# Storing the empty-row flags in node order, and dropping ScalarE's re-ordering copy, in a four-layer graph network

## The chip, the cores and the metric

The kernel runs on one core of a Trainium2 chip. The metric is the device time of one execution in microseconds (us), as the median of several runs. TensorE multiplies matrices, VectorE (DVE), ScalarE (ACT) and GpSimd (POOL) work on elements, and SyncE (SP) issues the DMAs. Each engine runs its own list of instructions in order and meets the others only at semaphores.

## What is computed

Four layers act on `x` of 8 batches, 1024 nodes and 64 features: a hypergraph layer, a graph attention, a two-step graph convolution and, last and by far the longest, a graph attention with eight heads of width 128 followed by an output attention. Each is wrapped as `x = x + layer(relu(layernorm(x)))`. The last one is:

```python
def gat_layer(x, graph, W, b):
    h = x @ W
    s = jnp.einsum('bnd,bmd->bnm', h, h) * graph
    s = jnp.where(s == 0.0, NEG_INF, s)
    a = jax.nn.softmax(s, axis=2)
    return jnp.einsum('bnm,bmd->bnd', a, h) + b
heads = jax.vmap(lambda W, b: gat_layer(flow_x, graph, W, b))(Wh, bh)
cat = jnp.moveaxis(heads, 0, 2).reshape(B, N, H * D)
x = jax.nn.leaky_relu(cat, negative_slope=0.01)
out = gat_layer(x, graph, W_out, b_out)
```

A score that is exactly zero counts as masked. In the output attention a node whose projected row `h` is all zero has only zero scores, so its column must be masked for every node. The kernel marks such nodes with flags, one per node and batch.

## The kernel before

`last_attention` does the last layer. It treats the work as 72 units: 64 head units (8 batches by 8 heads) and then 8 output units, one for each batch (units 64 to 71). A unit is a 1024 x 1024 attention, cut into 8 tiles of 128 rows (t = 0 to 7). All engines walk over the units with the same two loops, `for g in range(UNITS + 2)` and `for t in range(NT)`, written out by hand, and each queue's order is the order of that list. There is no scheduler.

For a tile, TensorE makes the scores in PSUM (line 589), VectorE masks them and takes the row maximum (line 720), ScalarE does the exponential in place in a ring of four tiles (line 805), and VectorE transposes the result (line 729). TensorE then multiplies by the values (line 609) one unit later. In tile step t of unit g VectorE does in this order: transpose the tile t-1, mask the tile t+2, and in the output units build the mask of the tile t+3 (line 706).

The mask of an output unit depends on the batch: `build_mask` takes the smaller of the graph's mask and `col_mask`, a 128 x 1024 bf16 array that holds each column's flag on all partitions (two buffers, one for even and one for odd batches). How it comes about:

- In head unit 8b+11 GpSimd writes `col_flag[:, b, :]`, 128 partitions by 8 tiles: partition p and tile t hold the flag of node 128 t + p.
- `store_flags(b)` on SP (line 472) sends it to the DRAM array `hid_col_rows`, in the order (p, t), 8 flags of 2 bytes in a row for each partition. It comes right after the store of the rows themselves, `save_shifted` (line 463).
- `spread_flags(b)` on SP (line 478), in iteration b+61 of SP's loop, reads the 1024 flags back onto all 128 partitions, into `col_wide`, again in the order (p, t). There is one `col_wide`, so it waits until the copy of batch b-1 has read it.
- `order_flags(b)` on ScalarE (line 854), in step t = 2 of unit b+63, turns the order (p, t) into (t, p), the order of the nodes, as it copies `col_wide` to `col_mask`. From b = 2 on it waits until the masks of batch b-2 have all been built.
- `build_mask` waits for this copy (`col_cast`) at the first tile of a batch, which it builds in step t = 5 of unit b+63.

SP's loop also holds, in order in an iteration g: the store and the spreading of the inverse row sums `inv_rows` and `inv_cols` (lines 512 and 516, head units only; GpSimd needs them in `normalise`, line 915), the copies of the value rows `x_rep` (line 458, four DMAs), `save_shifted`, `store_flags`, the store of an output batch (line 495), the load of an `x` batch (line 489), and `spread_flags` last. GpSimd in an output unit splits the projected rows in two parts (`split_y`, line 902) and adds to `x` (`add_x`, lines 951 and 952).

Of the kernel before, what the change touches and what calls it, by code (L numbers as in the profile page):

```python
# [9 lines left out]
BF16 = mybir.dt.bfloat16  # L10
AX = mybir.AxisListType.X

P = 128
B, N, F = 8, 1024, 64
NT = N // P
# [311 lines left out]
def last_attention(nc, m, w, d, x_saved):  # L327

    name = "hid"
    HEAD_UNITS = B * HEADS  # L330
    UNITS = HEAD_UNITS + B
# [5 lines left out]
    with ExitStack() as ctx:  # L337
        def sb(n, shape, dt=F32):
            return ctx.enter_context(nc.sbuf_tensor(f"{name}_{n}", shape, dt))

        def sem(n):
            return nc.alloc_semaphore(f"{name}_{n}")
# [18 lines left out]

        masks = sb("masks", [P, 2, N], BF16)
        x_in = wz[:].rearrange("p h d -> p (h d)").rearrange("p (k t f) -> p k t f", k=2, f=F)
        col_wide = sb("col_wide", [P, P, NT], BF16)
        col_mask = sb("col_mask", [P, 2, N], BF16)
        col_flag = sb("col_flag", [P, B, NT], BF16)
        row_flag = sb("row_flag", [P, B, NT])
# [3 lines left out]
        shifted = sb("shifted", [P, NT, F])  # L371
        inv_high = sb("inv_high", [P, 2, NT])
        inv_low = sb("inv_low", [P, 2, NT])
        col_rows = nc.dram_tensor("hid_col_rows", (B, P, NT), BF16).ap()

        gram_ready = sem("gram_ready")
        gram_hi = sem("gram_hi")
# [36 lines left out]
        flags_ready = sem("flags_ready")  # L414
        col_stored = sem("col_stored")
        col_spread = sem("col_spread")
        col_cast = sem("col_cast")
        mask_built = sem("mask_built")
        bias_loaded = sem("bias_loaded")
        rows_shifted = sem("rows_shifted")  # L420
# [28 lines left out]
        def _(sp):  # L449
# [19 lines left out]

            def store_flags(b):  # L470
                sp.wait_ge(flags_ready, 2 * b + 2)
                sp.dma_start(col_rows[b], col_flag[:, b, :]).then_inc(col_stored, 16)

            def spread_flags(b):
                sp.wait_ge(col_stored, 16 * (b + 1))
                if b:
                    sp.wait_ge(col_cast, b)
                sp.dma_start(col_wide[:].rearrange("p i t -> p (i t)"),
                             col_rows[b].rearrange("(a p) t -> a (p t)", a=1).to_broadcast([P, N]))\
                    .then_inc(col_spread, 16)  # L480

            def load_x(b):
# [26 lines left out]
            for g in range(UNITS + 2):  # L509
# [20 lines left out]
                if HEAD_UNITS <= g < UNITS - 1:  # L530
                    b = g - HEAD_UNITS + 1
# [11 lines left out]
                if HEAD_UNITS - 3 <= g < UNITS - 3:  # L543
                    spread_flags(g - HEAD_UNITS + 3)
# [143 lines left out]
        def _(dve):  # L688
# [11 lines left out]
            def build_mask(i):  # L700
                b, t = i // NT - HEAD_UNITS, i % NT
                if t == 0:
                    dve.wait_ge(col_cast, b + 1)
                if i >= HEAD_UNITS * NT + 2:
                    dve.wait_ge(masked_ready, i - 1)
                dve.tensor_tensor(masks[:, t % 2, :], m.mask[:, t, :], col_mask[:, b % 2, :], ALU.min)\  # L706
                   .then_inc(mask_built, 1)
# [51 lines left out]
            for g in range(UNITS + 2):  # L759
                n, u = g // HEADS + 1, g % HEADS  # L760
                for t in range(NT):
                    i = g * NT + t
# [16 lines left out]
        def _(act):  # L779
# [13 lines left out]
            def copy_y(g):  # L793
                if g:
                    act.wait_ge(y_split, g)
                act.copy(y_wide[:], wide(y_banks(g))).then_inc(y_copied, 1)  # L796
# [50 lines left out]
                else:  # L847
                    act.copy(share[:], m.ps_low[:, 0, :]).then_inc(out_taken, 1)  # L848

            def order_flags(b):  # L850
                act.wait_ge(col_spread, 16 * (b + 1))
                if b >= 2:
                    act.wait_ge(mask_built, (b - 1) * NT)
                act.copy(col_mask[:, b % 2, :].rearrange("p (t i) -> p t i", t=NT),
                         col_wide[:].rearrange("p i t -> p t i")).then_inc(col_cast, 1)

            def take_rows(b):
                act.wait_ge(rows_turned, b + 1)
                act.copy(m.h[:, :, b, :].rearrange("p (h c) f -> p h c f", h=2),
                         m.ps_low[:, 1, :].rearrange("p (c h f) -> p h c f", h=2, f=F)).then_inc(rows_back, 1)  # L860
# [9 lines left out]
            for g in range(UNITS + 2):  # L870
                n, u = g // HEADS + 1, g % HEADS
                for t in range(NT):
                    if g < UNITS:
                        exp_tile(g * NT + t)
                    if t == 0 and g + 1 < UNITS:
                        copy_y(g + 1)
                    if t == 0 and 2 <= g < HEAD_UNITS + 2:
                        activate(g - 2)
                    if t == 0 and g >= HEAD_UNITS + 2:
                        final_activate(g - 2)  # L880
                    if t == 2 and HEAD_UNITS <= g + 1 < UNITS:
                        order_flags(g + 1 - HEAD_UNITS)
                    if t == 3 and HEAD_UNITS <= g + 1 < UNITS:
                        copy_lo(g + 1)
                    if t == 6 and 1 <= g <= UNITS:
                        copy_z(g - 1)
                    if t == 6 and 2 <= g < HEAD_UNITS + 2:
                        take_out(g - 2)
                    if t == 6 and turn_back(g) is not None:
                        take_rows(turn_back(g))  # L890
                    if t == 6 and n < B and u in (3, 4):
                        round_rows(n, u - 3)
                    if t == 7 and g + 2 < UNITS:
                        round_y(g + 2)
# [1253 lines left out]
```

## Time and profile before

| | us |
|---|---|
| median of 3 runs (lowest to highest) | 2478.01 (2476.72 to 2479.23) |
| the profiled execution | 2476.72 |
| its span in the trace | 2475.0 |
| VectorE busy | 2115.2 (85%) |
| TensorE busy | 2103.4 (85%) |
| ScalarE busy | 1444.8 (58%) |
| GpSimd busy | 822.1 (33%) |

The span runs from the first to the last instruction of the trace; 1.7 us of the execution lie around it. A busy share over the whole span mixes the stages, so the rows below take the stretch of the change by itself.

### The profile page before, as it was taken

To read this page: it belongs to the slowest core of one execution; us is meant where nothing else is said; L and a number is where in the kernel's file an instruction comes from. 1 tells how busy PE (TensorE), PEld (TensorE's weight loads), DVE (VectorE), ACT (ScalarE), POOL (GpSimd) and SP (SyncE) were. 2 spreads that over 40 slices of the span, in tenths; PEclk is the share of its full clock that TensorE was granted. 3 is DMA by queue.
4 is the path that set the end of the run, shared out by engine and by line. 5 is a ranking of instruction groups with operands and counts; after the bars stand their busy time and mean duration, and the time that the engine had idled before them with its cause. 6 is when DMAs were issued, how large, how long until landed. Compare 5 with 4: busy or idle time off the path is not lost.

```text
span 2475.0 us, 59835 instructions
## 1 busy us (share of the span) xinstructions
PE 2103.4 (85%) x25470; PEld 1401.8 (57%) x25470; DVE 2115.2 (85%) x2864; ACT 1444.8 (58%) x2326; POOL 822.1 (33%) x473
## 2 busy tenths in 40 slices
PE   2868868477775947999999999999999999998886
PEld 1644436255454745666666666666666666665554
DVE  7548873768885347999999999999999999999995
ACT  2422231279982105666666666766667767766784
POOL 0029980000000003444444444444444444442221
PEclk8959999779987958999999999999999999999998
DMA  3000000000000012212012112121021211022442
GB/s 117 1 1 0 0 0 1 1 1 1 1 1 2 1 44 52 49 38 55 24 44 53 36 36 46 36 49 40 28 53 36 49 32 36 28 53 53 73 75 44
DMA packets 130078, 79.86 MB, mean 32 GB/s; under 512 B 116760, under 2 KB 117912, under 8 KB 129440
## 3 DMA queue, kind: packets, MB, share of 16 engines
q1 hardware_dynamic: 129824, 76.16, 13.1%
q8 instruction: 197, 3.23, 0.5%
q14 instruction: 57, 0.47, 0.1%
HBM read 67.44 MB, written 8.70 MB: 31 GB/s over the span
## 4 chain that ended last, share of the span: by engine, by line
PE 48%; DVE 7%; ACT 3%; issue 3%; POOL 0%; DMA 0%; SPq 0%; POOLq 0%; DVEq 0%; ACTq 0%
PE ps_low L609 20%; PE ps_score L589 18%; PE ps_low L621 4%; DVE x_sb L720 4%; ACT hid_z L813 3%; PE ps_low L637 3%; DVE hid_masks L706 2%; PE ps_low L574 2%; DVE hid_weights_t L729 1%; PE ps_low L553 1%; DVE hid_xs L692 0%; PE ps_low L561 0%; DMA hid_bias<-in_bh_t 0%; PE ps_low L629 0%; PE ps_low L650 0%
## 5 line engine op out<-in xcount | busy, mean ns | idle before, releaser
L805 ACT ACTIVATE x_sb<-x_sb,hid_neg_max 128x1024 f32<-128x1024 f32 x576 | 661.6, 1153 | 296.0 <-DVE hid_neg_max L720 295.9
L729 DVE STREAM_TRANSPOSE hid_weights_t<-x_sb 128x1024 f32<-128x1024 f32 x576 | 712.2, 1237 | 1.6 <-ACT x_sb L805 1.2
L720 DVE CUSTOM_DVE_ANT_0 x_sb<-ps_score,adj_mask,row_scale 128x1024 f32<-128x1024 f32 x512 | 638.9, 1248 | 16.1 <-PE ps_score L589 14.9
L609 PE MATMUL ps_low<-hid_weights_t,hid_x_rep 32*64 32x256 f32 x18432 | 576.8, 384 | 7.3 <-ACT hid_share L835 6.9
L589 PE MATMUL ps_score<-hid_y_hi,hid_xs 128*128 128x512 f32 x1152 | 521.7, 453 | 40.5 <-DVE hid_neg_max L720 35.4
L609 PEld LDWEIGHTS ps_low<-hid_weights_t,hid_x_rep 32*64 32x64 f32 x18432 | 392.6, 132 | 165.5 <-issue 94.5
L589 PE MATMUL ps_score<-hid_y_lo,hid_xs 128*128 128x512 f32 x1152 | 456.3, 396 | 0.0
L915 POOL TENSOR_TENSOR hid_z<-hid_z,hid_inv_cols 128x1024 f32<-128x1024 f32 x64 | 194.5, 3039 | 552.9 <-ACT hid_z L813 552.9
L589 PEld LDWEIGHTS ps_score<-hid_y_hi,hid_xs 128*128 128x128 f32 x1152 | 217.0, 188 | 267.3 <-issue 152.8
L589 PEld LDWEIGHTS ps_score<-hid_y_lo,hid_xs 128*128 128x128 f32 x1152 | 218.2, 189 | 43.8 <-issue 15.1
L907 POOL TENSOR_TENSOR hid_y_wide<-hid_y_wide,hid_y_hi 128x1024 f32<-128x1024 f32 x64 | 153.6, 2400 | 191.9 <-ACT hid_y_wide L796 191.9
L909 POOL TENSOR_TENSOR hid_y_lo<-hid_y_wide,marks 128x1024 fp32r<-128x1024 f32 x64 | 152.9, 2389 | 5.0
L168 PE MATMUL ps_low<-ident,gat_weights 128*128 128x128 f32 x512 | 79.9, 307 | 61.7 <-ACT gat_weights_t L257 55.6
L621 PE MATMUL ps_low<-hid_z,hid_wz 128*128 128x512 f32 x256 | 121.8, 598 | 4.5 <-DVE hid_xs L692 4.0
L168 PEld LDWEIGHTS ps_low<-ident,gat_weights 128*128 128x128 f32 x512 | 64.0, 157 | 85.9 <-issue 43.2
L805 ACT ACTIVATION_READ_ACCUMULATOR x_sb<-x_sb,hid_neg_max 128x1 f32 x576 | 111.7, 194 | 0.0
L813 ACT COPY hid_z<-ps_low 128x1024 f32<-128x1024 f32 x72 | 73.0, 1014 | 45.7 <-PE ps_low L609 45.7
L1801 POOL TENSOR_TENSOR h_sb<-h_sb,hyp_share 128x512 f32<-128x512 f32 x72 | 94.9, 1318 | 5.6
L74 POOL MEMSET gl_w<- 128x128 f32 x2 | 0.3, 204 | 282.2 <-POOLq L43 282.2
L789 ACT CAST hid_y_hi<-ps_low 128x1024 fp32r<-128x1024 f32 x72 | 73.0, 1014 | 29.9 <-PE ps_low L574 17.6
L1315 DVE SCALAR_TENSOR_TENSOR gat_sums<-gat_sums 128x1024 f32<-128x1024 f32 x64 | 77.7, 1214 | 6.5 <-ACT gat_sums L1279 6.5
L848 ACT COPY hid_share<-ps_low 128x512 f32<-128x512 f32 x56 | 33.0, 589 | 81.7 <-PE ps_low L637 81.7
(299 smaller groups left out, 3225.4 us busy)
## 6 DMA issues: line engine op xcount, KB each, us to landing
hid_inv_cols<-hid_inv_rows SPq DMA_DIRECT2D x64, 512.0 KB, 3.8
hid_x_rep<-hid_row_space SPq DMA_DIRECT2D x64, 256.0 KB, 5.6
adj_rows<-in_adj SPq DMA_DIRECT2D x8, 512.0 KB
marks<-hid_mark_rows SPq DMA_DIRECT2D x8, 512.0 KB, 5.5
x_sb<-in_x SPq DMA_DIRECT2D x2, 1024.0 KB, 6.0
x_saved<-x_sb SPq DMA_DIRECT2D x1, 2048.0 KB, 8.4
hid_row_space<-h_sb SPq DMA_DIRECT2D x8, 256.0 KB, 4.6
hid_row_space<-hid_shifted SPq DMA_DIRECT2D x8, 256.0 KB, 5.4
```

What stands on the lines that cost most here:

```text
L168: ins = pe.transpose(m.ps_turn[:, half, k * P:(k + 1) * P], a.weights[:, t % 3, j * P:(j + 1) * P], m.ident[:])
L589: ins = pe.matmul(m.ps_score[:, i % 2, half * HALF:(half + 1) * HALF], xs[:, batch_of(g) % 2, t * P:(t + 1) * P], y[g % 2][k][:, half * HA ...
L609: ins = pe.matmul(m.ps_low[c * F:(c + 1) * F, a, 0:NT * Q], x_rep[a * Q:(a + 1) * Q, batch_of(g) % 2, b, :], weights_t[a * Q:(a + 1) * Q, ...
L621: ins = pe.matmul(m.ps_low[:, half, :], wz[:, g % HEADS, :], z[:, half * HALF:(half + 1) * HALF], start=True, stop=True)
L720: dve.tensor_tensor_reduce(ring[:, i % RING, :], m.ps_score[:, i % 2, :], mask, scale, HUGE, ALU.add, ALU.min, neg_max[:, g % 2, t:t + 1]) ...
L729: dve.transpose(weights_t[:, g % 2, :, t, :], ring[:, i % RING, :].rearrange("p (b j) -> p b j", j=Q)).then_inc(tile_turned, 1)
L805: act.activation(ring[:, i % RING, :], ring[:, i % RING, :], ACT.Exp, scale=-1.0, bias=neg_max[:, g % 2, t:t + 1], accum_out=row_sum[:, g ...
L813: act.copy(z[:].rearrange("p (t a j) -> p a t j", t=NT, a=P // Q), m.ps_low[:, :, 0:NT * Q].rearrange("p a (t j) -> p a t j", j=Q)).then_i ...
L907: pool.tensor_tensor(y_wide[:], y_wide[:], y[g % 2][0][:], ALU.subtract).then_inc(y_lo, 1)
L909: pool.tensor_tensor(y[g % 2][1][:], y_wide[:], m.marks[:], ALU.add).then_inc(y_split, 1)
L915: pool.tensor_tensor(rows, rows, inv_cols[:].rearrange("p i t -> p t i"), ALU.mult)\
L1801: pool.tensor_tensor(rows[:, t, :], rows[:, t, :], s, ALU.add)\
```

## The change

The flags are stored in DRAM in node order: the store writes 1024 single elements of 2 bytes, one for each partition and tile, to places 2 bytes apart over the partitions and 256 bytes apart over the tiles. `spread_flags` then reads the row straight into `col_mask`; `col_wide`, the semaphore `col_cast` and ScalarE's `order_flags` go. The wait for the masks of batch b-2 moves from ScalarE to SP, and VectorE waits for the DMA itself.

```diff
-        col_wide = sb("col_wide", [P, P, NT], BF16)
...
-        col_rows = nc.dram_tensor("hid_col_rows", (B, P, NT), BF16).ap()
+        col_rows = nc.dram_tensor("hid_col_rows", (B, N), BF16).ap()
...
             def store_flags(b):
                 sp.wait_ge(flags_ready, 2 * b + 2)
-                sp.dma_start(col_rows[b], col_flag[:, b, :]).then_inc(col_stored, 16)
+                sp.dma_start(col_rows[b].rearrange("(t p) -> p t", p=P), col_flag[:, b, :],
+                             allow_slow_non_contiguous=True).then_inc(col_stored, 16)
...
             def spread_flags(b):
                 sp.wait_ge(col_stored, 16 * (b + 1))
+                if b >= 2:
+                    sp.wait_ge(mask_built, (b - 1) * NT)
                 if b:
-                    sp.wait_ge(col_cast, b)
-                sp.dma_start(col_wide[:].rearrange("p i t -> p (i t)"),
-                             col_rows[b].rearrange("(a p) t -> a (p t)", a=1).to_broadcast([P, N]))\
+                    sp.wait_ge(col_spread, 16 * b)
+                sp.dma_start(col_mask[:, b % 2, :],
+                             col_rows[b].rearrange("(a n) -> a n", a=1).to_broadcast([P, N]))\
                     .then_inc(col_spread, 16)
...
                 if t == 0:
-                    dve.wait_ge(col_cast, b + 1)
+                    dve.wait_ge(col_spread, 16 * (b + 1))
...
-            def order_flags(b):
-                act.wait_ge(col_spread, 16 * (b + 1))
-                if b >= 2:
-                    act.wait_ge(mask_built, (b - 1) * NT)
-                act.copy(col_mask[:, b % 2, :].rearrange("p (t i) -> p t i", t=NT),
-                         col_wide[:].rearrange("p i t -> p t i")).then_inc(col_cast, 1)
...
-                    if t == 2 and HEAD_UNITS <= g + 1 < UNITS:
-                        order_flags(g + 1 - HEAD_UNITS)
```

## Rows read from the trace of the kernel before

**Rows 1.** The page: busy time and share of the span.

```profile
PE 2103.4 (85%) x25470; PEld 1401.8 (57%) x25470; DVE 2115.2 (85%) x2864; ACT 1444.8 (58%) x2326; POOL 822.1 (33%) x473
```

**Rows 2.** Stretches: us, busy PE, PEld, DVE, ACT, POOL, granted clock, DMA share, GB/s.

```profile
2229.00:2445.00 216.00, 179.81 (x2864) 121.93 (x2863) 215.76 (x292) 155.99 (x285) 44.67 (x27) 0.98 0.40 68
```

**Rows 3.** Groups by line, 2229 to 2445 us: busy us, mean ns, idle before and releaser.

```profile
L589 PE MATMUL ps_score<-hid_y_hi,hid_xs 128*128 128x512 f32 x134 | 60.2, 449 | 29.3 <-DVE hid_neg_max L720 29.3
L706 DVE TENSOR_TENSOR hid_masks<-adj_mask,hid_col_mask 128x1024 bf16<-128x1024 bf16 x64 | 57.7, 901 | 0.0
...
L854 ACT COPY hid_col_mask<-hid_col_wide 128x1024 bf16<-128x1024 bf16 x8 | 16.7, 2087 | 0.0
```

**Rows 4.** The chain of waits, VectorE, 2200 to 2445 us: total, times, longest.

```profile
DVE hid_weights_t L729 <- ACT x_sb L805: 1.2, 2, 0.7
```

**Rows 5.** Timeline, start us, us: around the first re-ordering copy (unit 63).

```profile
2227.91 1.25 DVE L729 STREAM_TRANSPOSE hid_weights_t<-x_sb 128x1024 f32<-128x1024 f32 x1 [0.50 <-ACT x_sb L805]
...
2228.90 2.07 ACT L854 COPY hid_col_mask<-hid_col_wide 128x1024 bf16<-128x1024 bf16 x1
...
2230.88 1.14 ACT L805 ACTIVATE x_sb<-x_sb,hid_neg_max 128x1024 f32<-128x1024 f32 x1
...
2233.72 1.24 DVE L729 STREAM_TRANSPOSE hid_weights_t<-x_sb 128x1024 f32<-128x1024 f32 x1
```

**Rows 6.** Timeline of unit 68: the exponential behind a copy, and the transpose of its tile.

```profile
2361.37 1.19 ACT L805 ACTIVATE x_sb<-x_sb,hid_neg_max 128x1024 f32<-128x1024 f32 x1
...
2366.73 1.24 DVE L729 STREAM_TRANSPOSE hid_weights_t<-x_sb 128x1024 f32<-128x1024 f32 x1
```

**Rows 7.** Timeline of a head unit: SP's issues around the first flag store, GpSimd's normalise.

```profile
1194.36 0.32 SPq L516 DMA_DIRECT2D hid_inv_cols<-hid_inv_rows  x1
...
1195.20 0.58 SPq L472 DMA_DIRECT2D hid_col_rows<-hid_col_flag  x1
...
1203.00 2.96 POOL L915 TENSOR_TENSOR hid_z<-hid_z,hid_inv_cols 128x1024 f32<-128x1024 f32 x1 [9.13 <-ACT hid_z L813]
...
1213.18 0.32 SPq L512 DMA_DIRECT2D hid_inv_rows<-hid_row_inv  x1
```

**Rows 8.** The DMA view: packets; issues with KB each and median us to landing.

```profile
DMA packets 130078, 79.86 MB, mean 32 GB/s; under 512 B 116760, under 2 KB 117912, under 8 KB 129440
...
hid_inv_cols<-hid_inv_rows SPq DMA_DIRECT2D x64, 512.0 KB, 3.8
...
hid_row_space<-hid_shifted SPq DMA_DIRECT2D x8, 256.0 KB, 5.4
hid_col_wide<-hid_col_rows SPq DMA_DIRECT2D x8, 256.0 KB, 3.2
...
hid_inv_rows<-hid_row_inv SPq DMA_DIRECT2D x64, 4.0 KB, 1.8
...
hid_col_rows<-hid_col_flag SPq DMA_DIRECT2D x8, 2.0 KB, 5.3
```

**Rows 9.** Timelines of SP, VectorE and TensorE, unit 68 to 69: what stands around a spread.

```profile
2361.58 0.33 SPq L478 DMA_DIRECT2D hid_col_wide<-hid_col_rows  x1
2370.45 3.07 SPq L458 DMA_DIRECT2D hid_x_rep<-hid_row_space  x4
...
2369.06 0.69 DVE L706 TENSOR_TENSOR hid_masks<-adj_mask,hid_col_mask 128x1024 bf16<-128x1024 bf16 x1
...
2382.69 1.99 PE L609 MATMUL ps_low<-hid_weights_t,hid_x_rep 32*64 32x256 f32 x64 [0.54 <-ACT hid_share L835]
...
2397.13 0.69 DVE L706 TENSOR_TENSOR hid_masks<-adj_mask,hid_col_mask 128x1024 bf16<-128x1024 bf16 x1
```

**Rows 10.** Timeline of unit 64: two mask builds, and a GpSimd instruction beside the second.

```profile
2244.95 0.68 DVE L706 TENSOR_TENSOR hid_masks<-adj_mask,hid_col_mask 128x1024 bf16<-128x1024 bf16 x1
...
2247.41 2.39 POOL L902 TENSOR_TENSOR hid_y_lo<-hid_y_wide,hid_y_hi 128x1024 fp32r<-128x1024 f32 x1 [3.57 <-ACT hid_y_wide L796]
...
2247.89 2.45 DVE L706 TENSOR_TENSOR hid_masks<-adj_mask,hid_col_mask 128x1024 bf16<-128x1024 bf16 x1
```

More of the change, by code:

```diff
@@ L416, in last_attention @@
         col_spread = sem("col_spread")
-        col_cast = sem("col_cast")
         mask_built = sem("mask_built")
```

## The prediction, made before the changed kernel was run

> **What bounds the kernel now.** I read the page first, then cut out the stretch in which the removed copy runs, then asked who waits for whom in it, and last went through the timeline of the engines and of SP around single copies and stores.
>
> The page shows VectorE and TensorE level at 85% of the span and ScalarE at 58% [rows 1]. So ScalarE is not the busiest engine, but that says nothing about a single unit. The first re-ordering copy starts at 2228.90 us [rows 5], so the stretch that matters runs from 2229 us to VectorE's last masks at 2445 us. There VectorE is busy for 215.76 of 216 us, ScalarE for 156.0 and TensorE for 179.8 [rows 2]. VectorE has no room left; it sets the pace of this stretch. TensorE confirms it from the other side: its scores idle 29.3 us there, and what ends this idle time is VectorE's masking [rows 3]. The question for the change is therefore narrow: does VectorE ever wait for something that the copies hold back? The waits of VectorE from 2200 to 2445 us come to 1.2 us in 2 times, the longest 0.7 us [rows 4]. The later of the two stands ahead of the transpose at 2227.91, and the first copy starts at 2228.90 [rows 5]; no copy is behind either.
>
> **The removed copy.** ScalarE loses 8 copies of 2.09 us, 16.7 us in all [rows 3]. Each delays the exponential of tile 3 and what follows it. In unit 63, the tightest, this exponential starts at 2230.88 and takes 1.14 us, so it ends at 2232.02; VectorE transposes that tile at 2233.72 [rows 5]. The copy is hidden with 1.7 us to spare. In unit 68 the exponential ends at 2361.37 + 1.19 = 2362.56 and its transpose starts at 2366.73, 4.2 us later [rows 6]. Units 66 to 70 repeat this pattern. What hides the copy is VectorE's own work on the tiles before. If that cover were gone, the copies would cost up to their whole 16.7 us; as it stands, taking them out gives 0. Nor does the freed time start anything earlier that VectorE lacks: the next idle time of ScalarE ends on VectorE's masking again.
>
> VectorE's own work stays: 64 mask builds, 57.7 us [rows 3], the same masks and transposes. Its wait at the first build of a batch has another semaphore and the same kind of margin (below).
>
> **The scattered store.** Eight stores of 128 runs of 16 bytes become eight of 1024 runs of 2 bytes, 8 x (1024 - 128) = 7168 packets more than 130078 [rows 8]. The trace of before has no 2-byte runs. From below: no quicker than the store of today, 5.3 us to landing behind the row store [rows 8]. From above: the inverse-row store has 128 packets, 8 for each of 16 DMA engines, and lands in 1.8 us [rows 8]; if all of this were packet time it would be 0.225 us a packet, and 64 packets an engine would take 14.4 us. Behind the row store of 5.4 us [rows 8] that is 19.8 us. Nearest in kind is the row store itself: 1024 packets of 256 bytes, landed in 5.4 us. I take about 9 us, two such stores one behind the other. SP's own issue takes 0.58 us today [rows 7]; four `x_rep` issues of 1024 runs each take 3.07 us [rows 9], so 0.8 us is likely.
>
> What could that delay? SP does not wait for the landing until the flags are spread, at the earliest in iteration 61, and the stores come in iterations 11, 19, ..., 67. The next DMA on the queue is the inverse-row store of the next unit: the flag store's issue ends at 1195.20 + 0.58 = 1195.78, the next comes at 1213.18, 17.4 us later [rows 7]. The inverse columns that follow it have slack of their own: issued at 1194.36 + 0.32 and landed 3.8 us later [rows 8], at 1198.5, against a normalise at 1203.00 that was waiting for ScalarE [rows 7]; 4.5 us. So a landing up to about 17.4 + 4.5 = 22 us is hidden, and even my upper bound is. Cost 0.
>
> The Trainium skill speaks against this edit: "DMA: Bandwidth & Descriptors", Rules for kernel authors, says that a strided last dimension becomes one descriptor per element, and its Specifications say that transfers under 512 bytes make the DMA engine read, modify and write. Both would lengthen the landing, not the kernel, as long as the 22 us hold. No row of before shows a 2-byte packet.
>
> **The spread and its new wait.** The DMA is as large as before, 128 rows of 2 KB, 3.2 us to landing [rows 8]. From batch 2 on SP now waits until the masks of batch b-2 are built, where it waited for a copy of batch b-1. For batch 6 it issued at 2361.58; the last build of batch 4 ends at 2369.06 + 0.69 = 2369.75 [rows 9], so the spread moves 8.2 us later. It lands near 2373.3, and its first reader, the build at 2397.13 [rows 9], has 23.8 us left. Batches 2 to 7 are alike. Queued behind the waiting spread on SP are the `x_rep` copies: they were issued at 2370.45, when TensorE's part of the unit was done [rows 9]. The new wait ends 0.7 us before that, so they slip by at most one issue of 0.33 us, and up to 3.2 us more in the DMA queue. They are issued until 2373.52 and, at a landing like the row store's 5.4 us, are in place at 2378.9; with the slip at 2382.4, and their first matmul was at 2382.69, held by ScalarE [rows 9]. Should it slip by a us or two, the 29.3 us for which TensorE waits on VectorE take it up. Cost 0, upper bound about 1 us in each of 6 units, 6 us. I take 0, since both margins would have to fail together.
>
> **The sum.** 0 for the copies (bound -16.7), 0 for the stores, 0 for the spread (bound +6). The profiled execution took 2476.72 us, 1.7 more than its span of 2475.0, and would again take 2476.7. It was the lowest of the 3 runs, whose median of 2478.01 is 1.3 above; I forecast the median at 2478.0.
>
> **Rivals.**
>
> *The copies were on the path after all.* Then 8 x 2.09 = 16.7 us go and the time is 2461.3. For it: ScalarE is in order, and a copy does hold the exponentials. Against: VectorE is without a gap, and 1.7 us is the smallest margin. Chance 0.02.
>
> *GpSimd's instructions fall otherwise against VectorE's mask builds.* A build takes 0.68 us alone at 2244.95, but 2.45 us at 2247.89, when a GpSimd instruction had started at 2247.41: it ends at 2250.34, 0.5 us after that one's end at 2249.80 [rows 10]. Over the stretch such delays come to 57.7 - 64 x 0.69 = 13.5 us, and they are on VectorE's path. If the freed ScalarE let GpSimd start at better moments, up to 13.5 us would go: 2464.5. At worse ones, one more full hit of 1.8 us in each of 8 units adds 14 us: 2492. Against both: GpSimd's starts hang on ScalarE's copies of t = 0, ahead of the removed one, and ScalarE, busy for 156 of 216 us [rows 2], idles in between and so forgets the delay. The Trainium skill ("SBUF — State Buffer", Terms) describes the shared port pair of the two engines as an exclusive lock held for a whole instruction; the row agrees. Chance 0.03 for faster, 0.02 for slower.
>
> *The scattered store clogs the queue.* This is the one on the other side. Seven of the stores lie in head units; past 22 us of landing each further us costs 7 us, and it decides from 22.7 us on. At twice my packet price, 5.4 + 28.8 = 34.2 us, it would cost 7 x 12 = 85 us: 2563. Against: the nearest row lands in 5.4 us with as many packets. Chance 0.03. That the new wait costs more than my bound: 0.01.
>
> **Numbers.** Forecast 0.89, rivals 0.11. A difference of 0.2% (5 us) is about what a measurement tells from none. The forecast's own range is the spread of the runs shown, about 1.5 us each way, and the spread's bound of 6 us partly above: 2474 to 2482.5. This leaves out the rivals, about one in ten. Faster 0.05, same 0.89, slower 0.06.
>
> **What would show each step.** ScalarE's busy time falls from 1444.8 to about 1428 us, and VectorE stays at 2115 with the stretch of the output units as long as before, about 99.9% busy. The builds still take 57.7 us. The packets rise by about 7200, the flag store lands in 5 to 20 us, and the spread of batch 6 is issued near 2370 of the old time. VectorE's waits stay near 1.2 us, none of them on the spread. I am wrong if the builds' busy time moves by more than 5 us, if inverse rows are stored later within a unit with a flag store, or if VectorE begins to wait for ScalarE, TensorE or a DMA.

## The result: 69 us slower

| | before | after |
|---|---|---|
| median (lowest to highest), us | 2478.62 (2476.72 to 2480.64) | 2547.78 (2540.32 to 2553.97) |
| profiled execution, us | 2476.72 | 2546.85 |
| its span, us | 2475.0 | 2545.1 |

Ratio 1.028, 95% interval 1.024 to 1.031. The forecast was 2478.0 with a range up to 2482.5, and no change as the likely outcome. The median lies 70 us above the forecast.

The page of the profile after, against [rows 1] and the packets of [rows 8]:

```profile
PE 2136.4 (84%) x25470; PEld 1417.1 (56%) x25470; DVE 2120.1 (83%) x2864; ACT 1429.5 (56%) x2318; POOL 821.1 (32%) x473
...
DMA packets 137246, 79.86 MB, mean 31 GB/s; under 512 B 123928, under 2 KB 125080, under 8 KB 136608
```

The parts that were worked out are there. ScalarE has 8 instructions and 15.3 us less, the packets rose by 7168, exactly the number of the sum, and VectorE's busy time grew by 4.9 us only. So the profiled execution's 70 us of span came with almost no extra work: they are waiting time. The waits from 1100 us on show who waits (line, releaser: total, times, longest). TensorE's:

```profile
PE ps_low L610 <- issue: 23.1, 14, 7.3
PE ps_low L554 <- ACT hid_z L814: 11.9, 2, 7.7
```

and VectorE's:

```profile
DVE x_sb L721 <- PE ps_score L590: 47.4, 20, 11.7
DVE x_sb L721 <- remote: 20.1, 5, 7.2
```

"Issue" is waiting for nothing that the profile shows. "Remote" stands where a semaphore went up just before the engine started, but no instruction on record ended at that moment. Before, the same views gave 0.4 us once for TensorE's "issue", 2.7 us for VectorE's wait on the scores and nothing for "remote". The engine that set the pace almost without a gap now waits 67.5 us, two thirds of it for TensorE, and much of TensorE's own waiting is for nothing that the profile can name.

Where it happens is plain once each flag store is followed to the next store of inverse rows. Before, the distances of the seven stores in head units are 18.0, 18.6, 19.0, 17.1, 18.1, 19.0 and 17.6 us. After, they are 28.5, 32.3, 24.1, 17.3, 29.9, 29.2 and 26.3 us. That is 60.2 us more, out of 70.1; the other 9.9 us lie behind the eighth store and in the output units. The fourth store costs nothing.

The timeline around the first store shows the shape. Up to 1202 us both traces agree within 0.3 us:

```profile
1194.93 0.58 SPq L470 DMA_DIRECT2D hid_col_rows<-hid_col_flag  x1
...
1199.81 1.98 PE L610 MATMUL ps_low<-hid_weights_t,hid_x_rep 32*64 32x256 f32 x64
...
1202.53 0.39 PE L590 MATMUL ps_score<-hid_y_lo,hid_xs 128*128 128x512 f32 x1
1209.55 1.01 ACT L814 COPY hid_z<-ps_low 128x1024 f32<-128x1024 f32 x1 [8.25 <-remote]
1209.61 1.28 DVE L721 CUSTOM_DVE_ANT_0 x_sb<-ps_score,adj_mask,row_scale 128x1024 f32<-128x1024 f32 x1 [6.10 <-remote]
1210.62 1.97 PE L554 MATMUL ps_low<-ident,h_sb 128*64 128x128 f32 x16 [7.70 <-ACT hid_z L814]
...
1223.44 0.33 SPq L513 DMA_DIRECT2D hid_inv_rows<-hid_row_inv  x1
```

Some eight us after the store's issue all engines stop, and from 1209.6 on they start together. Before, the same copy of ScalarE started at 1201.90 and the same masking of VectorE at 1203.45. What they wait for had by then run on TensorE: ScalarE reads what the 64 matmuls of line 610 made, which end at 1199.81 + 1.98 = 1201.79, and VectorE the scores, which end at 1202.92. In the trace's semaphore records the increments that tell of the two come only at 1209.53 and 1209.59. Otherwise such an increment stands within 0.1 us of the end of its matmul. (The end of a matmul is modelled in the profile, its start recorded. So what is sure is that these matmuls started on time; whether they finished late or were only reported late, the trace does not tell.) The windows (us, busy PE, PEld, DVE, ACT, POOL, granted clock, DMA share, GB/s) add two things:

```profile
1194.00:1202.00 8.00, 8.00 (x201) 5.44 (x186) 8.00 (x11) 3.72 (x6) 0.00 (x0) 1.00 0.50 101
1202.00:1206.00 4.00, 0.91 (x4) 0.40 (x3) 1.51 (x3) 0.00 (x0) 0.00 (x0) 1.00 0.00 0
1206.00:1210.00 4.00, 0.00 (x0) 0.00 (x0) 0.39 (x1) 0.45 (x1) 0.00 (x0) 0.52 0.00 0
1210.00:1216.00 6.00, 5.38 (x24) 3.49 (x25) 2.06 (x3) 2.22 (x4) 3.86 (x2) 0.50 0.00 0
1216.00:1220.00 4.00, 3.84 (x14) 2.33 (x13) 3.56 (x5) 3.18 (x6) 0.29 (x1) 0.95 0.01 4
```

The DMA engines show a share of 0.00 while everything stands. Yet the store has not landed: a DMA tells of its landing by 16 increments of its semaphore, and the last that the trace keeps of this one (14 of the 16) is at 1212.2 us. So the records of its packets end long before its data has landed. And after some microseconds without a matmul TensorE's granted clock falls from 1.00 to 0.50, from 2.4 to 1.2 GHz, and comes back only from about 1216 us on. The matmuls that should catch up run at half speed: the 16 matmuls of line 554 take 1.97 us, where before (line 553) they took 1.09.

### The profile page after: what moved, and what is told of

It is laid out like the page before. It is cut to its first block, busy times and chain, and to the rows that moved or that the text cites. A ratio compares the mean times of both kernels' runs of the same rounds, so it can differ in the third digit from the quotient of the medians.

```text
span 2545.1 us, 59821 instructions
## 1 busy us (share of the span) xinstructions
PE 2136.4 (84%) x25470; PEld 1417.1 (56%) x25470; DVE 2120.1 (83%) x2864; ACT 1429.5 (56%) x2318; POOL 821.1 (32%) x473
## 4 chain that ended last, share of the span: by engine, by line
PE 46%; DVE 8%; issue 5%; ACT 3%; another core or an unknown queue 1%; POOL 0%; DMA 0%; SPq 0%; POOLq 0%; DVEq 0%; ACTq 0%
PE ps_low L610 19%; PE ps_score L590 17%; PE ps_low L622 4%; DVE x_sb L721 4%; PE ps_low L638 2%; ACT hid_z L814 2%; DVE hid_masks L707 2%; DVE hid_weights_t L730 2%; PE ps_low L575 2%; PE ps_low L554 1%; DVE hid_xs L693 0%; PE ps_low L562 0%; DMA hid_bias<-in_bh_t 0%; PE ps_low L630 0%
## 5 line engine op out<-in xcount | busy, mean ns | idle before, releaser
L610 PE MATMUL ps_low<-hid_weights_t,hid_x_rep 32*64 32x256 f32 x18432 | 594.6, 386 | 31.0 <-issue 23.1
L590 PE MATMUL ps_score<-hid_y_hi,hid_xs 128*128 128x512 f32 x1152 | 528.3, 459 | 37.1 <-DVE hid_neg_max L721 31.9
L610 PEld LDWEIGHTS ps_low<-hid_weights_t,hid_x_rep 32*64 32x64 f32 x18432 | 398.4, 133 | 200.3 <-issue 131.5
L590 PE MATMUL ps_score<-hid_y_lo,hid_xs 128*128 128x512 f32 x1152 | 461.8, 401 | 0.0
L918 POOL TENSOR_TENSOR h_sb<-h_sb,hid_share 128x512 f32<-128x512 f32 x56 | 74.3, 1326 | 33.1 <-ACT hid_share L849 33.1
```

Source lines behind the costliest of these rows:

```text
L590: ins = pe.matmul(m.ps_score[:, i % 2, half * HALF:(half + 1) * HALF], xs[:, batch_of(g) % 2, t * P:(t + 1) * P], y[g % 2][k][:, half * HA ...
L610: ins = pe.matmul(m.ps_low[c * F:(c + 1) * F, a, 0:NT * Q], x_rep[a * Q:(a + 1) * Q, batch_of(g) % 2, b, :], weights_t[a * Q:(a + 1) * Q, ...
```

## Experiments

**Which part of the change?** The first kernel is the changed one with only the layout of the store put back (so the flags are read back in the wrong order; nothing re-orders them). The other three are the kernel before, with its own flag store kept and one more store of 1024 runs to an unused DRAM array right behind it; only the pattern of the extra store differs.

```diff
# a1_contig: the changed kernel
-                sp.dma_start(col_rows[b].rearrange("(t p) -> p t", p=P), col_flag[:, b, :],
-                             allow_slow_non_contiguous=True).then_inc(col_stored, 16)
+                sp.dma_start(col_rows[b].rearrange("(p t) -> p t", p=P), col_flag[:, b, :])\
+                    .then_inc(col_stored, 16)
# a2_extra_dense: the kernel before; extra is (B, N) bf16
+            def extra_store(b):
+                sp.dma_start(extra[b].rearrange("(t p) -> p t", p=P), col_flag[:, b, :],
+                             allow_slow_non_contiguous=True).then_inc(extra_stored, 16)
...
                     store_flags(turn_back(g - 1))
+                    extra_store(turn_back(g - 1))
# a3_extra_spaced: extra is (B, N, 32) bf16, so runs of 2 bytes 64 bytes apart
+                sp.dma_start(extra[b].rearrange("(t p) e -> p t e", p=P)[:, :, 0], col_flag[:, b, :],
# a4_extra_64B: extra is (B, N, 16) f32, so dense runs of 64 bytes
+                sp.dma_start(extra[b].rearrange("(t p) e -> p t e", p=P),
+                             m.ident[:].rearrange("p (t e) -> p t e", t=NT),
```

> The changed kernel with its flag store put back to 128 runs of 16 bytes, in the order (p, t); the spread still goes straight into the mask row. The flags so stand at the wrong nodes: the re-ordering is left out. Theory A (the scattered 2-byte stores cost the time, all of it): as the kernel before, 2478 us within 5, and no stretch in which all engines stand still. Theory B (the moved wait, the direct spread or the missing ScalarE copy costs it): stays near 2545 us.

Measured: 2475.74 us, ratio 0.9997 (0.9988 to 1.0006). VectorE's waits are 2.8 and 1.2 us, TensorE's "issue" 0.6 us. So everything but the layout of the store is worth nothing: not the removed copies, not the spread, not its moved wait.

> The kernel before, with one more store after each flag store: the same flags as 1024 runs of 2 bytes, 2 bytes apart, into a scratch array in DRAM that nobody reads. Nothing waits for it but the end of the program. Theory A: 2545 us (2535 to 2555), though no engine needs the data. Theory B: 2478 us within 5. A third theory, that a slow landing holds back the next DMA of the queue, gives 2545 only if the inverse-row store is then seen to land late, with its engines otherwise running.

Measured: 2535.22 us against 2475.94, ratio 1.0237 (1.0215 to 1.0258). Nobody waits for this store before the kernel's end, and no flag is in another place. It still brings 59 us, with the same waits as in the changed kernel:

```profile
DVE x_sb L729 <- PE ps_score L598: 36.3, 19, 7.0
DVE x_sb L729 <- remote: 25.9, 4, 9.0
```

> The kernel before plus a scratch store of 1024 runs of 2 bytes for each batch, each run now 64 bytes from the next, so that no two share 64 bytes. If writes that fall close together in DRAM are what is slow (theory A1): 2478 us within 5. If the number of tiny packets is (theory A2): about 2545 us as with the dense scratch store.

Measured: 2475.35 us, ratio 1.0002 (0.9993 to 1.0012), with 138398 packets, as many as with the dense store, and a landing of 5.8 us.

> The kernel before plus a scratch store of 1024 runs of 64 bytes, dense, for each batch: as many packets, each 32 times as large. Theory A1 (small runs packed together): 2478 us within 5, since runs no longer share 64 bytes. Theory A2 (tiny packets by their number, whatever the address): 2478 if the size under 64 bytes matters, 2545 if only the count does. Together with the spaced store it says whether it is the count, the size or the spacing.

Measured: 2477.1 us, ratio 1.0008 (0.9998 to 1.0017), landing 5.6 us. So it is neither the number of packets nor their size. The Trainium skill ("DMA: Bandwidth & Descriptors", Specifications) puts a limit at 512 bytes, below which the DMA engine reads, modifies and writes. Packets of 2 and of 64 bytes are far below it, and both of these stores are free; being under that size is not what costs here.

**How near may the runs lie?** Again the kernel before with an extra store. `b1` has 32 bytes from run to run, `b2` 4 bytes, `b4` 4 bytes too, but in the order (p, t), so that neighbours in DRAM come from one partition. `b3` is `a2` with a wait on SP for the landing right behind the issue, to read it in its place.

```diff
# b1_extra_32B: extra is (B, N, 16) bf16; b2_extra_4B: (B, N, 2) bf16
+                sp.dma_start(extra[b].rearrange("(t p) e -> p t e", p=P)[:, :, 0], col_flag[:, b, :],
# b4_extra_own_line: extra is (B, N, 2) bf16
+                sp.dma_start(extra[b].rearrange("(p t) e -> p t e", p=P)[:, :, 0], col_flag[:, b, :],
# b3_extra_wait: a2, and behind the store
+                sp.wait_ge(extra_stored, 16 * (b + 1))
```

> The kernel before plus a scratch store of 1024 runs of 2 bytes per batch, 32 bytes apart: two runs in each 64 bytes. If a run costs by how many others share its 64 bytes, the dense store's 60 us fall to 60 x 1/31 = 2 us, inside the noise: 2476 us, up to 2480. If any sharing at all is as bad as the dense store: 2535 us.

Measured: 2475.69 us, ratio 0.9998 (0.9988 to 1.0009).

> As the dense scratch store, but with the runs 4 bytes apart: 16 in each 64 bytes instead of 32, written from four groups of partitions turned to two. If the writes to one 64-byte piece stand in line and this is the cost: about half of the dense store's 60 us, 2505 us (2490 to 2515). If only the total of writes counts: 2535 us. If runs must be at adjacent 2 bytes: 2476 us.

Measured: 2519.54 us against 2476.21, ratio 1.0182 (1.0153 to 1.0210).

> The same runs, 4 bytes apart, but in the order (p, t): the eight flags of a partition stand together, and 16 of them, from two neighbouring partitions, share 64 bytes; with t outermost the 16 come from 16 partitions. If the trouble is that several DMA engines write into one piece: 2476 us. If it is writes to one piece in close succession, whoever sends them: as the 4-byte store in node order, whatever that shows.

Measured: 2499.39 us, ratio 1.0087 (1.0067 to 1.0108). Nearness costs in either order, but in this one half as much.

> The dense scratch store, with SP waiting for it before it goes on, so that its landing can be read from SP's wait. If the standstill is the time that the writes take to be done: SP waits until the moment at which the other engines start again, 12 to 16 us after the issue. If the store lands within 6 us as the others do, the standstill is something that comes after it. Time as with the dense scratch store, 2535 us, perhaps a few us more where the wait lasts past the next inverse-row store.

Measured: 2535.89 us, ratio 1.0241 (1.0212 to 1.0271), the time of `a2`. SP's wait left no row in the trace, but the store's increments did. At the first, second and seventh of the eight stores all 16 are on record, and the last comes 18.8, 20.5 and 18.7 us behind the issue. That is longer than the 12 to 16 us expected.

**The landing by itself, and the dose.** `c1` puts four stores, each waited for before the next, into `ln3`, the layer norm ahead of the last layer, where SP has nothing else to do. `c2` is `a2` with the extra store made twice, to two arrays. `c3` is `a2` with only the tiles t = 0 and 1, a quarter of the runs, just as dense.

```diff
# c1_probe_ln3: the kernel before
+                for i, spaced in enumerate((False, True, False, True)):
+                    if spaced:
+                        to = g.spaced[i].rearrange("(t p) e -> p t e", p=P)[:, :, 0]
+                    else:
+                        to = g.dense[i].rearrange("(t p) -> p t", p=P)
+                    sp.dma_start(to, m.mask[:, :, i], allow_slow_non_contiguous=True).then_inc(probed, 16)
+                    sp.wait_ge(probed, 16 * (i + 1))
# c2_extra_twice: extra is (2, B, N)
+                for k in range(2):
+                    sp.dma_start(extra[k, b].rearrange("(t p) -> p t", p=P), col_flag[:, b, :],
# c3_extra_quarter
+                sp.dma_start(extra[b].rearrange("(t p) -> p t", p=P)[:, 0:2], col_flag[:, b, 0:2],
```

> The kernel before with four stores of 1024 runs of 2 bytes in the layer norm ahead of the last layer, where VectorE and ScalarE work and TensorE has nothing to do: dense, 64 bytes apart, dense, 64 bytes apart, each waited for by SP before the next is issued. The distances between the issues are the landing times. If a dense store takes as long to be done as the standstills last, its distance is 12 to 16 us and that of a spaced one 3 to 6. If VectorE also stops for several us in the middle of its chain, the whole core is held; if it runs on without a gap, what is held is TensorE's supply. The layer norm of 21 us then ends only when the four have landed, about 35 us after its start: some 15 us more in all.

Measured, in the DMA view from 865 to 935 us (issues, KB each, median us to landing):

```profile
ln_dense<-adj_mask SPq DMA_DIRECT2D x2, 2.0 KB, 14.8
ln_spaced<-adj_mask SPq DMA_DIRECT2D x2, 2.0 KB, 2.8
```

The same 1024 runs of 2 bytes land five times later when they lie side by side. VectorE's chain of the layer norm went on beside them without a new gap, and so did its exchange of semaphores with ScalarE. So the engines are not simply frozen.

> Two dense scratch stores after each flag store instead of one, to different places. If each store holds the core for its own length, one behind the other: twice the 59 us of one and some more, since less of it is hidden: 2590 to 2615 us. If the two pass side by side: 2535 us, as with one.

Measured: 2596.76 us against 2478.29, ratio 1.0479 (1.0458 to 1.0500): 118 us, twice the 59 of one store.

> The dense scratch store cut to two of eight tiles: 256 runs of 2 bytes, still 32 in each 64 bytes. If all the writes stand in one line (theory C1): a quarter of the length, 3 to 4 us in place of 14, shorter than what the engines can ride out: 2476 to 2485 us. If each 64-byte piece has a line of its own and these run side by side (theory C2): as the whole store, 2535 us.

Measured: 2580.35 us, ratio 1.0421 (1.0398 to 1.0444). A quarter of the runs costs 102 us, more than all of them. Neither expectation held, and the waits show no new kind of stall, only longer ones:

```profile
DVE x_sb L729 <- remote: 54.3, 5, 15.3
DVE x_sb L729 <- PE ps_score L598: 39.9, 21, 11.9
```

**What sets the landing, and what it holds back.** `d1` is the probe of `c1` with 14 patterns. `d2` and `d3` ask whether the engines stop for each other or each for itself: at the same place ScalarE gets 500 copies of one element and TensorE 600 matmuls of one column, with no wait among them. Six probe stores are issued at the same place, dense in `d2` and 64 bytes apart in `d3`.

```diff
# d1_probe_patterns, d2_stream_dense, d3_stream_spaced: the kernel before
+                for i, (to, cols) in enumerate(g.probes):
+                    sp.dma_start(to, m.mask[:, cols, i], allow_slow_non_contiguous=True).then_inc(probed, 16)
+                    sp.wait_ge(probed, 16 * (i + 1))
# d2, d3 only
+                for i in range(500):
+                    act.copy(spot[:, i:i + 1], m.ident[:, 0:1])
...
+                for i in range(600):
+                    pe.matmul(m.ps_score[:, 0, i:i + 1], m.ident[:], m.ident[:, 0:1], start=True, stop=True)
```

> The kernel before with fourteen small stores of 2-byte runs in the layer norm ahead of the last layer, each waited for by SP before the next one is issued, so that the distance of two issues is the first one's landing time: runs 2, 4, 8, 16, 32 and 64 bytes apart, then half, a quarter and an eighth of the dense store, then the order (p, t) with runs 4 and 8 bytes apart, the dense one again, a quarter with 64 bytes between the runs, and a mark. If the law is how many runs share 64 bytes: about 15, 8, 5, 4, 3 and 3 us. If what counts is how few pieces the writes fall on at one time, the quarter of the dense store takes longer than the whole one's 15 us although it has 256 runs, and the eighth longer per run still; if the count matters, 4 and 2 us. The kernel's time grows by the sum and says nothing more.

Measured: each store is issued when the one before has landed, so a landing is the distance from one start to the next in SP's timeline. The first six have 2, 4, 8, 16, 32 and 64 bytes from run to run; then dense halves (512 runs), quarters (256) and eighths (128); 4 and 8 bytes apart in the order (p, t); dense again; a quarter at 64 bytes; and a mark.

```profile
869.86 0.39 SPq L100 DMA_DIRECT2D probe_g<-adj_mask  x1
883.86 0.38 SPq L100 DMA_DIRECT2D probe_g<-adj_mask  x1
892.13 0.36 SPq L100 DMA_DIRECT2D probe_g<-adj_mask  x1
897.84 0.36 SPq L100 DMA_DIRECT2D probe_g<-adj_mask  x1
900.54 0.36 SPq L100 DMA_DIRECT2D probe_g<-adj_mask  x1
903.25 0.36 SPq L100 DMA_DIRECT2D probe_g<-adj_mask  x1
905.75 0.36 SPq L100 DMA_DIRECT2D probe_half<-adj_mask  x1
919.63 0.36 SPq L100 DMA_DIRECT2D probe_quarter<-adj_mask  x1
934.57 0.33 SPq L100 DMA_DIRECT2D probe_eighth<-adj_mask  x1
950.58 0.60 SPq L100 DMA_DIRECT2D probe_own<-adj_mask  x1
958.26 0.55 SPq L100 DMA_DIRECT2D probe_own<-adj_mask  x1
964.22 0.37 SPq L100 DMA_DIRECT2D probe_again<-adj_mask  x1
978.05 0.36 SPq L100 DMA_DIRECT2D probe_quarter<-adj_mask  x1
979.61 0.33 SPq L100 DMA_DIRECT2D probe_mark<-adj_mask  x1
```

| runs of 2 bytes | landed after, us |
|---|---|
| 1024, dense (again: 13.8) | 14.0 |
| 1024, 4 bytes apart (order (p, t): 7.7) | 8.3 |
| 1024, 8 bytes apart (order (p, t): 6.0) | 5.7 |
| 1024, 16, 32 and 64 bytes apart | 2.7, 2.7, 2.5 |
| 512, 256 and 128, dense | 13.9, 14.9, 16.0 |
| 256, 64 bytes apart | 1.6 |

How many runs there are does not matter; 128 dense ones take no less than 1024. As one of the expectations had it, fewer runs even land a little later. What matters is how many of them share a short piece of DRAM. The reading that fits is that writes to one piece follow each other while different pieces go side by side. No run shows how a write proceeds inside the memory, so this stays a reading. From 16 bytes of distance on nothing is left of the effect.

**The landing in its place.** These are landings of a store by itself. In the last layer the trace keeps most of the 16 increments of each dense store. The last one kept, a lower bound of the landing, lies this far behind the issue:

| | last increment kept, us | time added, us |
|---|---|---|
| changed kernel | 16.9 to 18.1 | 69 |
| `a2`, extra store | 16.9 to 19.1 | 59 |
| `c3`, a quarter of it | 21.2 to 24.0 | 102 |
| `b2`, 4 bytes apart | 9.8 to 13.6 | 43 |
| `b4`, the same in the order (p, t) | 11.2 to 14.4 | 23 |
| `a3`, 64 bytes apart | 5.4 to 6.3 | 0 |

So `c3` does not land like `a2` there. Its mean is 22.7 us against 17.8, and eight times this difference is 39 us, near the 43 us that it costs more. Why fewer runs land later in the last layer, no run shows; `b2` and `b4` differ by a factor of two with about the same landing. Other writes are late too. The store of the rows, issued right ahead of the flags, is the same in both kernels; before and after:

```profile
hid_row_space<-hid_shifted SPq DMA_DIRECT2D x8, 256.0 KB, 5.4
hid_row_space<-hid_shifted SPq DMA_DIRECT2D x8, 256.0 KB, 9.4
```

> The kernel before with six dense stores, one behind the other, in the layer norm ahead of the last layer, and beside them 600 tiny matmuls on TensorE and 500 tiny copies on ScalarE in straight code, which wait for nothing. About 90 us of standing stores. If the stores freeze whole engines: both streams and VectorE show gaps of several us at the same moments. If only an engine's supply of code is held back: each stream has a few gaps, at its own moments, once in some hundred instructions. If only waits between engines are held back: no gap in the streams.

> The control: the same streams beside six stores whose runs lie 64 bytes apart, some 18 us in all. No theory expects gaps of over 1 us in either stream, unless the streams outrun their own supply of code; those gaps are then to be taken off what the dense stores show.

Measured (2709.09 and 2712.26 us, one execution each; the streams are extra work in both). ScalarE's stream in `d2`, with a dense store in flight all the time:

```profile
883.48 12.40 ACT L132 COPY ln_spot<-ident 128x1 f32<-128x1 f32 x132
897.16 24.78 ACT L132 COPY ln_spot<-ident 128x1 f32<-128x1 f32 x264 [1.28 <-issue]
924.17 9.97 ACT L132 COPY ln_spot<-ident 128x1 f32<-128x1 f32 x104 [2.23 <-issue]
```

and in `d3`, where the six spaced stores had landed by 886.4 us, just before the stream began, so that it ran with no store in flight:

```profile
886.46 46.75 ACT L132 COPY ln_spot<-ident 128x1 f32<-128x1 f32 x500
```

These copies wait for no semaphore and no data. Yet beside the dense stores the stream breaks twice, 264 instructions apart, and between the breaks it runs at full rate. An engine that waits for another, or that is slowed in its memory, would not look like this; one that has run out of instructions would. The first break ends at 897.16 us, and by 897.37, when SP issues the next store, the one before has landed. The queues that carry the code, in the window 886 to 901 us, first `d2`, then `d3` (packets, MB, share of 16 engines):

```profile
q14 instruction: 1, 0.01, 1.2%
q8 instruction: 1, 0.02, 0.9%
```

```profile
q8 instruction: 1, 0.02, 0.4%
q14 instruction: 1, 0.01, 0.2%
```

Of 16 x 15 = 240 us the same two packets take 2.9 and 2.2 us beside the dense store, 0.5 and 1.0 us with none (queues 14 and 8). TensorE's stream took 253.7 us in both, without a gap: at 0.42 us for a matmul with its weight load it uses up its code more slowly than ScalarE at 0.094 us a copy. So a dense store does hold back code. But the two breaks come to 3.5 us beside six stores, against 59 us for eight stores in the last layer.

**Is it the same in the last layer?** Queue 8 carries 197 packets and TensorE has 50940 of the 59821 instructions, so its code is likely most of that queue. Behind each flag store one packet of queue 8 comes 3 to 4 us after the issue in both kernels, at the third 2 us. The next one, and what TensorE did:

| flag store in a head unit | 1 | 2 | 3 | 4 | 5 | 6 | 7 |
|---|---|---|---|---|---|---|---|
| before: next code packet, us behind the store | 11 | 7 | 7 | 16 | 11 | 7 | 7 |
| after: the same | 21 | 19 | 6 | 18 | 19 | 16 | 9 |
| after: TensorE's longest wait, us, and what ended it | 7.7 ScalarE | 3.9 issue | 4.5 VectorE | none | 4.2 ScalarE | 7.3 issue | 3.2 issue |
| after: longest delay of an increment by TensorE, us | 7.7 | none | 5.3 | none | 5.1 | none | 1.7 |
| distance to the next inverse rows longer by, us | 10.5 | 13.7 | 5.1 | 0.2 | 11.8 | 10.2 | 8.7 |

("None" stands for waits under 2.5 us and delays under 1 us.) At the second, sixth and seventh store it looks like code held back. TensorE stops in the middle of line 610 and waits for nothing on record, from about where it fetched its next code before. At the sixth:

```profile
2055.22 1.96 PE L610 MATMUL ps_low<-hid_weights_t,hid_x_rep 32*64 32x256 f32 x56
2064.44 1.13 PE L610 MATMUL ps_low<-hid_weights_t,hid_x_rep 32*64 32x256 f32 x8 [7.26 <-issue]
```

At the first, third and fifth, 27 of the 60 us, a lack of code for TensorE does not explain the standstill. Its matmuls started on time, and what comes late are their increments, for which ScalarE and VectorE wait. Behind the first store the engines went on at 1209.6 us without any packet having moved. The window 1200 to 1215 us after, and of the kernel before its packets and its code:

```profile
DMA packets 0, 0.00 MB, mean 0 GB/s; under 512 B 0, under 2 KB 0, under 8 KB 0
DMA packets 145, 0.02 MB, mean 1 GB/s; under 512 B 144, under 2 KB 144, under 8 KB 144
...
q8 instruction: 1, 0.02, 0.5%
```

The next code packet came 21 us behind this store, when the engines had run again for 7 us, so its lateness follows from the standstill there and does not cause it. In the kernel before, and with the free stores `a1`, `a3`, `a4` and `b1`, no increment by any engine of the last layer is late by 1 us. In every run with costly stores some are. The probes in the layer norm cannot tell why: TensorE gives no increment there.

The fourth store costs nothing in the changed kernel, and TensorE's next code packet there is not due before 16 us. But in `a2` the distance behind the fourth store is 26.5 us, 9 more than before, with 6.5 us of "issue" on TensorE. So when the next packet is due does not decide it. What is shown is that a dense store costs the time, and that two things are late behind it, code and TensorE's increments. How much each is worth, and what they wait for, stays open.

## Why the prediction was wrong

- *The removed copies, 0 with a bound of -16.7 us.* Right: `a1` is 0.9997 of before. ScalarE's busy time is 1429.5 us, forecast 1428.
- *The packets, +7168, and SP's issue.* Right for the packets. The issue is 0.58 us as before; 0.8 was guessed.
- *The landing, 9 us between 5.3 and 19.8.* Too short: alone it is 13.8 to 15.4 us (`c1`, `d1`), and in the changed kernel the last increment kept comes after 16.9 to 18.1. The nearest row was badly chosen: the row store has as many packets, but in runs of 256 bytes. The number of packets is the same, their size turned out not to matter (`a3`, `a4`), and what does matter, how near the runs lie, no row of before showed. The landing still lies inside the bounds and below the 22 us up to which I called it hidden, so its size was not the mistake that made the forecast wrong.
- *"What could that delay?": a landing up to 22 us is hidden, cost 0.* This is the step that failed. I priced the store by who waits for it and by the next DMA of its queue, both from rows that hold up. `a2` shows that this list is not all that a store can delay: nobody waits for its extra store, and it costs 59 us; in the changed kernel the stores cost 69. Well before 22 us engines stop that have nothing to do with the store: behind six of the seven in head units ScalarE stands from 6 to 9 us behind the issue until 14.6 to 19 us, near the landing. VectorE, which had been without a gap [rows 2], has no room for that, and a spell of half the clock can follow. What is held back is not a DMA of SP's queue but, on record, the loading of code (`d2`; TensorE's "issue") and TensorE's increments. I counted neither, although the queues of code stand in the profile's DMA table.
- *The rival "the scattered store clogs the queue".* It named the right instruction and the right side, with a chance of 0.03, but not the mechanism. It wanted 34 us of landing and a delay in SP's queue, deciding from 22.7 us on; `b2` costs 1.8% with stores that land in 8.3 us alone, and the last increment kept in the layer comes after at most 13.6. Two signs that I had named did come: inverse rows are stored later behind a flag store, and VectorE waits for TensorE.
- *The Trainium skill's rules at that step* ("DMA: Bandwidth & Descriptors", Rules for kernel authors). That a strided last dimension becomes one descriptor per element is what the packets show, +7168. I took such rules as being about the landing alone; the price was paid by others. The same page ("Two DMAs through the same engine are not ordered") says that the reading and the writing side of a DMA engine are separate queues, and that what an engine has finished reading it need not have finished writing. The windows agree: a DMA share of 0.00 from 1202 us on, while the store issued at 1194.93 still gives increments up to 1212.2.
- *The spread and its new wait, 0 with a bound of +6.* Right by `a1`. As forecast, the spread of batch 6 is issued right ahead of the `x_rep` copies, 1.4 us before them instead of the 8.9 us of [rows 9]:

```profile
2407.01 0.34 SPq L479 DMA_DIRECT2D hid_col_mask<-hid_col_rows  x1
2408.38 4.78 SPq L456 DMA_DIRECT2D hid_x_rep<-hid_row_space  x4
```

- *GpSimd against VectorE's mask builds, faster or slower.* Did not come about: the builds take 59.4 us in the changed kernel, 57.7 before.
- *The range.* Its lower end of 2474 is not what the text adds up: 2478.0 less 1.5 is 2476.5. It changes nothing, as the time lies far above.

No kernel here beats the one before. The rest of the change without the scattered store is worth nothing (`a1`), so there is no better half to keep, and what stays is the contiguous store with ScalarE's free copy.

Open: why TensorE's increments come late behind some stores, and its code behind others; whether both wait in the DMA engines or in the memory; why a quarter of the dense store (`c3`) lands later than the whole in the last layer, though alone they land alike; and why the order (p, t) at 4 bytes (`b4`, 0.9%) costs half of what the node order does (`b2`, 1.8%) at nearly the same landing. Where a delay falls against what the engines need differs from kernel to kernel, which may be part of the last two; no run tested it.

## What to carry to other kernels

Price a DMA not only by who waits for it and what is next on its queue. It can hold back things that the kernel does not write down, such as the loading of instructions, of which this unrolled kernel fetches a piece every 4 to 13 us around the stores (queue 8, before). When many small runs are written to DRAM, keep them contiguous per partition or 32 bytes from one to the next (`b1`, free; at 16 bytes only the landing alone was measured, 2.7 us), and leave the re-ordering to an engine with slack. A probe that issues the store twice with a wait between tells its landing alone in one run; in its place it can be longer, as in `a2` and `c3`. The price shows only when the same extra store stands where the real one would, as in `a2`.

## What the hardware showed that I had not expected

- 2-byte writes side by side in DRAM land after 14 to 16 us, whether 1024 or 128 of them; at 16 bytes of distance after 2.7 us. In the busy last layer the dense ones take 17 to 24 us.
- Beside such a write of 2 KB, code packets of 16 KB and 8 KB take 2 to 3 us instead of 0.5 to 1, and ScalarE's stream of instructions that wait for nothing broke for 1.28 and 2.23 us.
- Behind such a write TensorE's semaphore increments came up to 7.7 us after the matmuls that give them, at three of seven stores, and the engines that wait for them stood.
- In the chain of waits this appears as "issue" on TensorE (23.1 us against 0.4) and "remote" on VectorE (20.1 against 0), with idle DMA engines in the windows.
